# Stores of a bilinear interaction from two queues: even ones by SyncE, odd ones by ScalarE

### What is the reference?

```python
i_idx, j_idx = jnp.triu_indices(32, k=1)          # 496 pairs of 32 fields
v_i = feature_emb[:, i_idx, :]                    # (2048, 496, 64)
v_j = feature_emb[:, j_idx, :]
proj = jnp.einsum('bpd,pde->bpe', v_i, bilinear_W)
return proj * v_j                                 # (2048, 496, 64) float32
```

### What does the change do?

Even stores stay with SyncE; odd ones are issued by ScalarE, among its copies. Each of the two issuers waits for the landing of its own previous store, so at most two stores are under way, as before. `copies_before(s)` is the number of copies that ScalarE has done before it comes to store s: 3, 5, 7, 9, 11, 12, 13, 14, 15, 16 for s = 1, 3, ..., 19, and 16 from there on. Store 1 also waits for the load of the rest of w.

```diff
-    IN_FLIGHT = 2
+    QUEUES = 2
...
-            for s in range(STEPS):
+            for s in range(0, STEPS, QUEUES):
                 c, t = divmod(s, TILES)
-                if s >= IN_FLIGHT:
-                    f = s - IN_FLIGHT
+                if s >= QUEUES:
+                    f = s - QUEUES
                     sp.wait_ge(stored[f % STAGES], 16 * (f // STAGES + 1))
                 sp.wait_ge(unit_done, UNITS * (s + 1))
                 sp.dma_start(out_v[c, t, :, :], stage[:, s % STAGES, :]).then_inc(stored[s % STAGES], 16)
...
         def scalar_program(act):
-            for p in range(STEPS // 2):
+            def copies_before(s):
+                return min(STEPS // 2, s + 2 if s < TILES * 2 else (s + 13) // 2)
+
+            def copy(p):
                 act.wait_ge(turned, p + 1)
...
                 nc.scalar.copy(stacked[:, :, :, :], turn[:, :, :, :]).then_inc(xT_ready, 1)
+
+            copied = 0
+            for s in range(1, STEPS, QUEUES):
+                c, t = divmod(s, TILES)
+                for p in range(copied, copies_before(s)):
+                    copy(p)
+                copied = copies_before(s)
+                if s >= QUEUES:
+                    f = s - QUEUES
+                    act.wait_ge(stored[f % STAGES], 16 * (f // STAGES + 1))
+                else:
+                    act.wait_ge(rest_loaded, 16)
+                act.wait_ge(unit_done, UNITS * (s + 1))
+                act.dma_start(out_v[c, t, :, :], stage[:, s % STAGES, :]).then_inc(stored[s % STAGES], 16)
+
+            s = STEPS - 1
+            act.wait_ge(stored[s % STAGES], 16 * (s // STAGES + 1))
```

More of the change, by code:

```diff
@@ L149, in sync_program @@
                 sp.dma_start(out_v[c, t, :, :], stage[:, s % STAGES, :]).then_inc(stored[s % STAGES], 16)
-            for s in range(STEPS - IN_FLIGHT, STEPS):
-                sp.wait_ge(stored[s % STAGES], 16 * (s // STAGES + 1))
+            s = STEPS - QUEUES
+            sp.wait_ge(stored[s % STAGES], 16 * (s // STAGES + 1))
         def gpsimd_program(pool):
```

### What does the profiler show before the change?

One profiled execution on the slowest core, in us unless ns is written; L12 is line 12 of the kernel. 1 busy time (PEld: TensorE's weight loads), 2 busy tenths in 40 slices (PEclk: granted clock), 3 DMA queues, 4 the chain that ended last, 5 costly groups with the idle time before them and its releaser, 6 DMA issues.

```text
span 122.3 us, 1280 instructions; the slowest of 8 cores (120.8 to 122.7 us)
## 1 busy us (share of the span) xinstructions
PE 79.1 (65%) x440; PEld 40.5 (33%) x440; DVE 78.3 (64%) x156; ACT 10.7 (9%) x17; POOL 0.7 (1%) x6
## 2 busy tenths in 40 slices
PE   0002289799998989899899999999998850000000
PEld 0000045344444535445364463554554410000000
DVE  0000007779898898989999999999999991000000
ACT  4000010110110101011010010110110000000000
POOL 2000000000000000000000000000000000000000
PEclk9999999999999999999999999999999998555555
DMA  2999999999999988999999799999989999998994
GB/s 35 295 274 319 324 332 318 318 337 427 379 356 330 340 319 369 379 340 353 343 332 350 311 395 356 348 343 343 358 348 345 350 350 343 366 358 324 366 361 197
DMA packets 6261, 40.77 MB, mean 333 GB/s; under 512 B 624, under 2 KB 624, under 8 KB 6256
## 3 DMA queue, kind: packets, MB, share of 16 engines
q1 hardware_dynamic: 6256, 40.70, 93.9%
HBM read 8.19 MB, written 32.51 MB: 333 GB/s over the span
## 4 chain that ended last, share of the span: by engine, by line
DVE 33%; PE 29%; DMA 10%; issue 9%; SPq 1%; ACT 1%; DVEq 0%
DVE stage L256 26%; PE slot L207 23%; DMA x_sb<-x 10%; DVE stage L247 7%; PE turn_bank L191 6%; ACT xT L173 1%; SPq L129 1%; SPq L125 0%; DVEq L239 0%
## 5 line engine op out<-in xcount | busy, mean ns | idle before, releaser
L207 PE MATMUL slot<-w_raw,xT 64*128 64x448 f32 (+12 forms) x376 | 69.9, 489 | 7.1 <-DVE stage L256 4.0
L256 DVE TENSOR_TENSOR stage<-slot,x_sb 128x448 f32<-128x448 f32 (+12 forms) x124 | 52.9, 484 | 20.2 <-PE slot L207 19.6
L207 PEld LDWEIGHTS slot<-w_raw,xT 64*128 64x128 f32 x376 | 33.6, 190 | 37.0 <-issue 15.3
L247 DVE TENSOR_TENSOR stage<-slot,x_sb 128x960 f32<-128x960 f32 (+7 forms) x32 | 29.4, 919 | 2.8 <-PE slot L207 2.6
L191 PE MATMUL turn_bank<-ident,x_sb 128*128 128x128 f32 x64 | 11.2, 296 | 13.9 <-DMA x_sb<-x 13.9
L173 ACT COPY xT<-turn_bank 128x512 f32<-128x512 f32 x16 | 9.4, 586 | 80.5 <-PE turn_bank L191 80.5
L191 PEld LDWEIGHTS turn_bank<-ident,x_sb 128*128 128x128 f32 x64 | 6.9, 145 | 21.8 <-issue 16.8
L173 ACT ACT_TABLE_LOAD x1 | 1.3, 1283 | 0.7 <-PEq L304 0.7
L159 POOL TENSOR_SCALAR_AFFINE_SELECT ident<-ident 128x128 f32<-128x128 f32 x1 | 0.3, 294 | 0.2 <-POOL ident L157 0.2
L157 POOL MEMSET ident<- 128x128 f32 x1 | 0.2, 205 | 0.3 <-POOLq L304 0.3
L304 POOL MEMSET const-bfloat16-1.0<- 128x1 bf16 x1 | 0.1, 102 | 0.0
## 6 DMA issues: line engine op xcount, KB each, us to landing
out<-stage SPq DMA_DIRECT2D x32, 992.0 KB, 5.8
x_sb<-x SPq DMA_DIRECT2D x4, 1008.0 KB, 11.5
w_raw<-w SPq DMA_DIRECT2D x1, 2976.0 KB, 20.2
w_raw<-w SPq DMA_DIRECT2D x2, 496.0 KB, 6.9
```

The source lines that it names most:

```text
L207: nc.tensor.matmul(slot[number % SLOTS][:, half * BANK:half * BANK + (q - p) * E], stacked[half * D:(half + 1) * D, g, s % 2, :], w_raw[ha ...
L247: done = nc.vector.tensor_tensor(bass.AP(out_a.tensor, out_a.offset, [out_a.ap[0], ((b - a) * E, 2), (E, n), (1, E)]), slot[number % SLOTS ...
L256: done = nc.vector.tensor_tensor(stage[:, s % STAGES, a * E:(a + q - p) * E].rearrange("b (p e) -> b p e", e=E), slot[number % SLOTS][:, h ...
```

### How long did it take before?

| | |
|---|---|
| time, median of 3 | 123.84 us (123.78 to 124.07) |
| the profiled execution | 124.12 us |
| its span on the page's core | 122.3 us (120.8 to 122.7 on the 8 cores) |
| TensorE matmul busy | 79.1 us, 65% |
| VectorE busy | 78.3 us, 64% |
| ScalarE busy | 10.7 us, 9% |
| DMA | 40.77 MB, 333 GB/s over the span |
| granted TensorE clock | 0.915 to 0.928 |

### Faster or slower?

Run time went up by 6.3%.

The changed kernel takes 131.72 us (131.21 to 132.49, 4 runs) against 123.81 us (123.68 to 124.07, 4 runs) for the kernel before: ratio 1.063, 95% interval 1.059 to 1.068. It is 7.9 us slower. Core 2, the slowest in the kernel after, had a span of 122.3 us before and has 130.3 us now; the slowest core before was core 5, with 122.7 us.

The account below looks back on a forecast made before the run. Taken as bound by its stores: store 9 leaves at 67.9 us, then 46 us of pairs and 18 us of lone stores make 132 us of span; 1.1 us to measured time gives 133, taken as 134 us, range 129 to 142.

Parts of the forecast that it names:

- Stores bind the kernel, not compute: Kernel before: DMA engines always busy from 50 to 70 us, and for 15 us from 103 us emptying stage tiles, compute idle.
- Stores 5, 7 and 9 can't leave before 47.5, 57.8 and 67.9 us: ScalarE's program: copies ahead of these stores follow TensorE's turns at 46.9, 57.2, 67.3 us; store 9 leaves 13 us later.
- The even stores run on: SyncE's queue meanwhile: one store at a time, at best 4.6 us after the last issue, an even step every 5 us.
- The DMA engines idle for about a third of 41 to 68 us: While odd stores are held, the DMA engines fall idle for about a third of 41 to 68 us.
- eight pairs at 5.7 us: From 67.9 us, with twelve odd and about eight even stores left: eight pairs at 5.7 us, 46 us.
- four odd stores alone at 4.6 us: At the end, after the pairs: four odd stores left alone at 4.6 us each, 18 us.
- Stores that fall into step: Stores of both queues waiting for a landing at once would add time: 134 us taken in place of 133.
- The strongest way to the other side: Lone stores get full rate, last odd ones 2.85 us apart: stays at 124 us; chance of within 0.3% given as 0.03.

### Why was the prediction right?

The forecast was 134 us (129 to 142), slower; measured 131.72 us. The main cause is the one it named: the changed program makes ScalarE do copies ahead of stores 5, 7 and 9 (7, 9 and 11 copies in all) whose turns TensorE makes only later, so these stores leave late, and the queue of the even stores alone can't keep the DMA engines full. For store 9 the last such copy waits for the turn of step 18, nine steps behind the store's own. In the changed kernel store 9 left at 66.5 us, 0.06 us after the start of such a copy; in the kernel before at 53.4 us. With the two queues kept and only the copies done first that are due when the store can leave (8 ahead of store 9), store 9 left at 52.6 us and the kernel took 124.03 us, the same as the 124.03 us of the kernel before (ratio 0.996 to 1.003).

Step by step:

- *Stores bind the kernel, not compute.* Right: in the 15 us from 103 us the kernel before kept its DMA engines busy (share 1.00, 354 GB/s) with compute done. In the changed kernel TensorE's and VectorE's busy times are the same, and the time follows the stores.
- *Stores 5, 7 and 9 can't leave before 47.5, 57.8 and 67.9 us.* Right in kind, each 1.4 to 1.5 us too late: they left at 46.01, 56.34 and 66.46 us. The copies of this core came 0.9 us earlier than those the forecast read (they started at 45.95, 56.28 and 66.40 us), and the store's issue doesn't wait for the end of the 0.59 us copy, as the forecast assumed; it begins 0.06 us after its start.
- *The even stores run on, one at a time, at best 4.6 us apart, and can't overtake the compute.* The last part never came to bear: SyncE issued each of them when its own previous store had landed, not when data came. From 37 to 69 us, the stretch in which the odd stores were held, they were 4.1 to 7.1 us apart, 5.3 us on average.
- *The DMA engines idle for about a third of 41 to 68 us.* Nearly: shares of 0.63 over 9 us and 0.76 over 20 us leave 0.37 x 9 + 0.24 x 20 = 8.1 us of 29 idle, 28%. In windows of 2 us from 43, 53 and 63 us they moved 8, 0 and 20 GB/s.
- *Then eight pairs at 5.7 us, 46 us.* Right: from the issue of store 9 at 66.5 us to that of store 25 at 113.3 us are 46.8 us, 5.85 us a pair. In the kernel before, 22 stores from 53.4 to 118.1 us took 5.88 us a pair.
- *Then four odd stores alone at 4.6 us, 18 us.* Too large. 4.6 us was the shortest landing of the kernel before, that of its last store, with another one under way for the first 2.7 us of it. From the issue of store 25 the rest took 17.0 us: the first of the four, still beside store 30, 5.3 us, and the three after it 3.9, 3.8 and 4.0 us.
- *Stores that fall into step would add to it, so 134 and not 133.* They did not: landings of the two queues alternated as long as both had stores, and a pair cost the 5.85 us above. The 2.3 us by which 134 is too high are the sum of misses that partly cancel: 1.4 us for the start, 1.0 for the lone stores and 1.0 for this allowance, less 0.8 for the pairs and 0.4 for the difference between span and time (130.3 and 131.78 us in the profiled run, 1.5 in place of 1.1).
- *The strongest way to the other side: a lone store follows the last at nearly no gap, so that the even queue makes up for the odd one and the time stays at 124 us.* Not so. At the end, lone stores follow each other 3.8 us apart, where two under way leave one every 2.9 us.

How much each part weighs was measured too. With one copy less ahead of store 9 and of the odd stores behind it, store 9 left 4.9 us earlier and the kernel took 129.51 us. With the wait for those copies alone put into the one queue of the kernel before, it took 137.47 us: the wait by itself costs 13.4 us, and the second queue wins back more than 5 us of it, since the even stores aren't behind the held ones. With store 29 moved to SyncE, so that the last stores shared the time, it took 129.73 us: the lopsided end is worth about 1.8 of the 7.9 us, and comes from the held stores, since with only the due copies first there is no such end.

The change of queue by itself gains nothing and costs nothing that these runs can measure. The Trainium skill, "DMA: Bandwidth & Descriptors", section "Issuing engines are not separate DMA queues", says that DMAs started by the scalar or sync engine run on the same 16 DMA engines and interleave, and that starting them from several engines saves only the sequencer's time to start them. This case agrees: 124.03 us from one queue and 124.03 us from two with the due copies first, 344 GB/s and 339 GB/s between 70 and 90 us from one queue and from the two of the changed kernel, and an issue took only 0.33 us on SyncE and 0.34 us on ScalarE.

The lone stores at the end, in windows of the changed kernel, core 2 (ACT busy, granted clock, DMA share, GB/s); store 29 was issued at 122.49 us:

```profile
121.90:122.20 0.30, 0.00 (x0) 0.50 0.11 28
122.20:122.49 0.29, 0.00 (x0) 0.50 0.00 0
122.49:123.30 0.81, 0.00 (x0) 0.50 0.00 0
123.30:123.60 0.30, 0.00 (x0) 0.50 1.02 423
...
124.00:125.00 1.00, 0.00 (x0) 0.50 1.07 436
...
126.00:127.00 1.00, 0.00 (x0) 0.50 0.00 0
```

Between two lone stores the DMA engines move nothing for about 1.2 us: some 0.3 us before the next issue, while the last store's landing is awaited, and some 0.8 us behind it. The same page of the Trainium skill, section "Anatomy of one DMA — SWDGE (gpsimd) path", puts a fixed cost of about 2 us on a DMA, most of it the receipt of the last write, measured on GpSimd's path. On ScalarE's queue here both differ: the gap is 1.2 us, and 0.8 us of it lies between the issue and the first byte.

### What carries over to other kernels?

When stores move to an engine that also does work, each store stands behind everything ahead of it in that engine's program. Check for each store when the last thing ahead of it is released, in the trace of the kernel before: work that is done early in program order can be late in time. Where stores bind the kernel, as here, a held store isn't made up for by a second queue unless that queue alone can fill the DMA engines; count the stores left in each queue when the hold ends, since the longer one finishes alone.

### What was not expected?

- ScalarE's issue of a store began 0.06 us after the start of the copy ahead of it (66.40 and 66.46 us), not after its 0.58 us. Nothing in that program makes the issue wait for the copy's end. Where a wait for the finished copy was put ahead of the store (in the one queue), the issue came 0.06 us after the copy's end, at 67.86 us for a copy of 0.59 us that started at 67.21. The copies took 0.58 to 0.59 us with or without an issue beside them.
- At the end a lone store (992 KB, 1.016 MB) moved at up to 436 GB/s, against 354 GB/s with two under way in the end stretch of the kernel before. Its cycle of 3.8 us is about 2.6 us of transfer and 1.2 us of gap, and that is one reason why the lone tail cost less than forecast. Being alone isn't what makes the rate: right after the first hole, with stores 5 and 6 both under way, it was as high. What sets it was not tried. The window of the changed kernel, core 2 (last three columns: granted clock, DMA share, GB/s):

```profile
47.00:49.00 2.00, 1.75 (x14) 0.77 (x10) 2.00 (x5) 0.00 (x0) 0.00 (x0) 1.00 1.06 440
```
